# Softmax setup on the vector engine, and the edge-weight bias as a product with turned features

## The edit

Setup leaves GpSimd. The marks go on the vector engine before its first chunk; the selection array (now one compare of 128 x 7,272 in place of eight pairs of instructions) and the parts of w1 go there after its last chunk, before it reads the softmax sums; the bias parts go there at the end of phase 1. The destination-tile gathers start at chunk 6, one in every second chunk. In phase 1 the bias product of each tile goes; the gathered features of a step are turned by TensorE, copied to SBUF by ScalarE, and multiplied by the 16 x 16 bias (block diagonal in 128 x 128) into the PSUM of the turned messages. Later phases keep the bias product.

```diff
-        s_f, s_g = (within(extra + (2 + k) * T, T).bitcast(i32) for k in range(2))
+        s_f, s_g = (ends[:, k * T:(k + 1) * T].bitcast(i32) for k in range(2))
+        ps_xt = bank(7, RW + P)[:, RW:RW + P]
         def ps_out(p):
-            return bank(7, RW) if p == 1 else bank(5, RW)
+            return bank(7, CH)[:, 2 * RW:3 * RW] if p == 1 else bank(5, RW)
...
-            sp.wait_ge(start_made, 1)
-            sp.dma_start(start_d.rearrange("(p t) -> p t", p=P), start).then_inc(start_stored, 16)
             for dst_ap, src_ap in ((src_i, src_row), (prv_i, dst_before_row), (s_p, src_p),
                                    (last_sb[:, 0:1], dst_last), (last_sb[:, 1:2], dst_after)):
                 sp.dma_start(dst_ap, src_ap).then_inc(edges_loaded, 16)
+            sp.wait_ge(start_made, 1)
+            sp.dma_start(start_d.rearrange("(p t) -> p t", p=P), start).then_inc(start_stored, 16)
...
             sp.wait_ge(marks_stored, 16 * 2)
-            sp.wait_ge(sel_made, 1)
+            sp.wait_ge(groups_made, 1)
...
-            def side(c, b, r):
...
             def find_near(c, b, r):
-                if not (isinstance(c, int) and 22 <= c < 22 + HI):
+                if not (isinstance(c, int) and 6 <= c < 6 + 2 * HI and c % 2 == 0):
                     return
...
-            pipeline(pool, [(gather0, 0), (weigh, 4), (split_ef, 4), (side, 0), (find_near, 0)], lead=50)
+            pipeline(pool, [(gather0, 0), (weigh, 4), (split_ef, 4), (find_near, 0)], lead=58)
...
                         else:
                             pool.wait_ge(w_free, s_ * 2 + (halves_before(p) - 2))
+                            if p == 1:
+                                pool.wait_ge(xt_ready, s_ - 2)
...
+            def copy_xt(s_, h, b, r):
+                act.wait_ge(xt_ready, s_ + 1)
+                if started(s_, 2):
+                    act.wait_ge(scan_done, s_ - 1)
+                if started(s_, 3):
+                    act.wait_ge(in_ready, s_ - 2)
+                s.copy(xt[b], ps_xt).then_inc(xt_copied, 1)
...
-                    half_steps(act, [(gelu1, 0, None), (gelu2, 1, None), (store_h2, 2, None),
+                    half_steps(act, [(gelu1, 0, None), (gelu2, 1, None), (store_h2, 2, None), (copy_xt, 6, 0),
                                      (copy_y(p), 10, 0), (store_y(p), 11, 0)])
...
-                    te.transpose(ps_in, sent, ident).then_inc(in_ready, 1)
+                    if p == 1:
+                        pe.wait_ge(xt_copied, s_ + 1)
+                        te.matmul(ps_in, sent, ident, start=True, stop=False)
+                        te.matmul(ps_in, nw[:, W_EDGE, :], xt[b], start=False, stop=True).then_inc(in_ready, 1)
+                    else:
+                        te.transpose(ps_in, sent, ident).then_inc(in_ready, 1)
+
+                def turn_x(s_, h, b, r):
+                    pe.wait_ge(xg3_loaded[b], rows_in(1, r, b))
+                    pe.wait_ge(pick_done, s_ + 1)
+                    if started(s_, 1):
+                        pe.wait_ge(xt_copied, s_)
+                    if started(s_, 3):
+                        pe.wait_ge(scan_done, s_ - 2)
+                        pe.wait_ge(y_copied, s_ - 2)
+                    te.transpose(ps_xt, xg3[:, b, :], ident).then_inc(xt_ready, 1)
...
+                    if p == 1:
+                        pe.wait_ge(xt_copied, min(s_ + 3, S) if isinstance(s_, int) else s_ + 3)
                     te.transpose(ps_out(p), run[b], ident).then_inc(out_ready, 1)
...
-                        te.matmul(o, hb[q][:, k * P:(k + 1) * P], kw3_sb[:, :], start=True, stop=False)
-                        last = te.matmul(o, ones_low[:, :], bias_rows[:, 0, 0:W], start=False, stop=True)
+                        last = te.matmul(o, hb[q][:, k * P:(k + 1) * P], kw3_sb[:, :], start=True, stop=p == 1)
+                        if p > 1:
+                            last = te.matmul(o, ones_low[:, :], bias_rows[:, 0, 0:W], start=False, stop=True)
...
-                                    (turn_out, 10, 0), (turn_in, 8, 1)])
+                                    (turn_out, 10, 0), (turn_x, 4, 1), (turn_in, 8, 1)])
...
+            dve.wait_ge(edges_loaded, 16 * 5)
+            done(v.tensor_tensor(prv_i, row_i, prv_i, ALU.subtract), False)
+            done(v.tensor_scalar(end_f, src_i, float(GROUP * P), float(P), ALU.is_ge, ALU.mult), False)
+            done(v.tensor_scalar(key_f, src_i, float(2 * GROUP * P), float(P), ALU.is_ge, ALU.mult), False)
+            done(v.tensor_scalar(tmp_i, src_i, P - 1, None, ALU.bitwise_and))
+            done(v.tensor_scalar(keep_h, prv_i, 0.0, None, ALU.is_equal), False)
+            done(v.tensor_tensor(key_f, key_f, end_f, ALU.add))
+            done(v.tensor_tensor(key_h, key_f, tmp_i, ALU.add))
+            dve.sem_inc(marks_made, 1)
...
+            dve.sem_inc(groups_made, 1)
             dve.wait_ge(loaded, 16 * N_LOADS)
+            split([w1_p[:, k, :] for k in range(3)], w1_f[:, :])
+            for k in range(3):
+                done(v.tensor_scalar(w1_p[:, k, :], w1_p[:, k, :], part_row[k], None, ALU.mult))
+            done(v.tensor_tensor(w1_p[:, 0, :], w1_p[:, 0, :], w1_p[:, 1, :], ALU.add))
+            done(v.tensor_tensor(w1_sb[:, :], w1_p[:, 0, :], w1_p[:, 2, :], ALU.add))
+            dve.sem_inc(edge_weights_made, 1)
+            done(v.tensor_tensor(sel[:, :, :], places[:, :].unsqueeze(1).broadcast_to([P, T, GROUP]),
+                                 s_f.unsqueeze(2).broadcast_to([P, T, GROUP]), ALU.is_equal))
...
+                if p == 1:
+                    biases()
                 dve.wait_ge(agg_ready, p)
```

More of the change, by code:

```diff
@@ L36 @@
 L0, L1, L2, L3 = 0, 1, 1 + DEPTH, 3 + DEPTH
-W_ROOT, W_1A, W_1B, W_2A, W_2B, NWM = 0, 4, 5, 6, 7, 8
+W_ROOT, W_1A, W_1B, W_2A, W_2B, W_EDGE, NWM = 0, 4, 5, 6, 7, 8, 9
 B_ROOT, B_1A, B_1B, B_2A, B_2B, B_BIAS, B_GAMMA, B_BETA, NBR = 0, 4, 5, 6, 7, 8, 9, 10, 11
@@ L304, in gnn_resnorm @@
         xs_r = take(CH)
+        xt = [take(P) for _ in range(3)]
         yg, agg = take(NF), take(NF)
@@ L341, in gnn_resnorm @@
         edges_loaded, x_loaded = sem("edges_loaded"), sem("x_loaded")
-        zeroed, xn_made, consts_made = sem("zeroed"), sem("xn_made"), sem("consts_made")
+        zeroed, xn_made, edge_weights_made = sem("zeroed"), sem("xn_made"), sem("edge_weights_made")
         start_made, start_stored = sem("start_made"), sem("start_stored")
-        bits_made, marks_made, marks_stored, sel_made = sem("bits_made"), sem("marks_made"), sem("marks_stored"), sem("sel_made")
-        setup_chain, side_chain = sem("setup_chain"), sem("side_chain")
+        marks_made, marks_stored, groups_made = sem("marks_made"), sem("marks_stored"), sem("groups_made")
+        setup_chain = sem("setup_chain")
         lasts_made, masks_made, masks_by_act, found = sem("lasts_made"), sem("masks_made"), sem("masks_by_act"), sem("found")
@@ L356, in gnn_resnorm @@
         msg_ready = sem("msg_ready")
+        xt_ready, xt_copied = sem("xt_ready"), sem("xt_copied")
         in_ready, scan_done, out_ready, y_copied = sem("in_ready"), sem("scan_done"), sem("out_ready"), sem("y_copied")
@@ L453, in load_others @@
                     sp.dma_start(y_d[EP:EP + 1, :], spare[:, W:W + F]).then_inc(zero_rows_stored, 16)
-                if c == 8:
-                    sp.wait_ge(marks_made, 2)
+                if c == 1:
+                    sp.wait_ge(marks_made, 1)
                     sp.dma_start(keep_d.rearrange("(p t) -> p t", p=P), keep_h).then_inc(marks_stored, 16)
@@ L540, in _ @@
         def _(pool):
[L541 to L553, removed]
             def gather0(c, b, r):
@@ L592, in split_ef, with find_near @@
                 g.tensor_tensor(ef_p[2], ef_f, ef_p[1], ALU.subtract).then_inc(ef_made, 1)
-            def side(c, b, r):
-                if not isinstance(c, int):
+            def find_near(c, b, r):
+                if not (isinstance(c, int) and 6 <= c < 6 + 2 * HI and c % 2 == 0):
                     return
[L597 to L603, removed]
-                if c == 6:
[L605 to L646, removed]
@@ L648, in find_near @@
-            def find_near(c, b, r):
-                if not (isinstance(c, int) and 22 <= c < 22 + HI):
-                    return
-                if c == 22:
+                if c == 6:
                     pool.wait_ge(marks_stored, 16 * 2)
                     pool.wait_ge(base_made, 1)
-                h = c - 22
+                h = (c - 6) // 2
                 pool.indirect_dma_start(near[:, h, :], None, dst_tile,
                                         bass.IndirectOffsetOnAxis(ap=tile_of[:, h:h + 1], axis=0)).then_inc(near_loaded[h * FIND // HI], 16)
-            pipeline(pool, [(gather0, 0), (weigh, 4), (split_ef, 4), (side, 0), (find_near, 0)], lead=50)
+            pipeline(pool, [(gather0, 0), (weigh, 4), (split_ef, 4), (find_near, 0)], lead=58)
@@ L913, in _ @@
             pe.wait_ge(loaded, 16 * N_LOADS)
```

(33 more changed lines are left out.)

## What the kernel has to compute

```python
# L0: per edge and per (i, o), a softmax over the edges of one destination
e1 = (efeat @ W_msg + b_msg).reshape(E, 16, 16) * feat[src][:, :, None]
e2 = (efeat @ W_attn + b_attn).reshape(E, 16, 16) * feat[src][:, :, None]
attn = exp(e2 - segment_max(e2, dst)[dst]); attn /= segment_sum(attn, dst)[dst]
x = layernorm(x + segment_sum(e1 * attn, dst).sum(axis=1))
# L1: edge network, then four passes
h = gelu(gelu(edge_attr @ kW1 + kb1) @ kW2 + kb2)
w = (h @ kW3 + kb3).reshape(E, 16, 16)
for i in range(4):
    msg = einsum('ei,eio->eo', nodes[src], w)
    nodes = gelu(segment_sum(msg, dst) * inv_deg + nodes @ root_W[i] + root_b[i])
```

## The kernel as it stood

| what | before |
|---|---|
| median of 3 runs | 6840.03 us |
| the profiled execution: time, span | 6844.13 us, 6842.3 us |
| mean granted TensorE clock, share of full speed | 0.918 |
| busy, share of the span | PE 82%, DVE 87%, POOL 73%, ACT 45% |
| 100 to 200 us: DVE, POOL busy | 61.65, 88.86 us of 100 |
| 400 to 600 us: DVE, POOL busy | 185.82, 173.93 us of 200 |
| 600 to 1000 us: DVE, POOL busy | 392.07, 321.50 us of 400 |
| 2400 to 2550 us (p = 1): PE, DVE busy; granted clock | 150.00, 112.97 us of 150; 1.00 |
| DVE on 128 x 808: L1137, L1071 | 0.57, 1.00 us |

### One profiled run, no edit

The page is one execution under the profiler, slowest core; times in us unless marked ns, Lnnn a source line. Parts: engine busy times, 40 slices in busy tenths (PEclk is TensorE's granted clock), DMA queues, the critical chain, the costliest instruction groups (busy, mean ns, idle before and its releaser), DMA issues. The chain is left out here.

```text
span 6842.3 us, 149994 instructions
## 1 busy us (share of the span) xinstructions
PE 5576.6 (82%) x42499; PEld 4018.6 (59%) x42499; DVE 5966.8 (87%) x6901; ACT 3076.0 (45%) x5200; POOL 5025.5 (73%) x4657
## 2 busy tenths in 40 slices
PE   5567776767676599997999799979997996968885
PEld 3333333334343366664888588858886896955553
DVE  6799999999999777775999799979997996959996
ACT  4455666666666433332444344435443000015553
POOL 8888777777777566665777677767776776767775
PEclk8788889898989799998999899989998998979998
DMA  4344444454545433332444344434443332322221
GB/s 127 111 140 150 156 162 157 160 159 159 160 158 161 118 99 100 99 99 74 117 117 117 85 113 117 117 84 115 117 118 83 76 78 54 78 43 52 53 52 35
DMA packets 821079, 747.15 MB, mean 109 GB/s; under 512 B 307526, under 2 KB 568513, under 8 KB 820732
## 3 DMA queue, kind: packets, MB, share of 16 engines
q1 hardware_dynamic: 447868, 346.07, 19.2%
q10 hardware_dynamic: 237552, 311.17, 13.0%
q0 software_dynamic: 135568, 88.78, 8.1%
HBM read 427.63 MB, written 317.85 MB: 109 GB/s over the span
## 5 line engine op out<-in xcount | busy, mean ns | idle before, releaser
L679 POOL DMA_INDIRECT xg<-node_table,idx x3166 | 3018.0, 953 | 1181.4 <-issue 867.1
L992 PE MATMUL psum<-kw_sb,arena 128*128 128x256 f32 x6464 | 1802.5, 381 | 0.0
L944 PE MATMUL psum<-arena 128*128 128x144 bf16 x22410 | 1531.1, 228 | 188.5 <-ACT arena L810 121.3
L944 PEld LDWEIGHTS psum<-arena 128*128 128x128 bf16 x22410 | 1448.8, 98 | 295.3 <-issue 240.4
L1320 DVE TENSOR_REDUCE arena<-arena 128x64 f32<-128x1024 f32 x1010 | 1222.1, 1210 | 204.3 <-PE psum L962 203.9
L1311 DVE TENSOR_TENSOR arena<-psum,xg 128x1024 f32<-128x1024 f32 x1010 | 1225.3, 1213 | 94.3 <-PE psum L993 57.5
L562 POOL DMA_INDIRECT xg<-in_x_rep,idx x808 | 1094.1, 1354 | 258.4 <-issue 220.0
L992 PEld LDWEIGHTS psum<-kw_sb,arena 128*128 128x128 f32 x6464 | 993.7, 192 | 384.1 <-issue 96.6
L1151 DVE TENSOR_TENSOR_SCAN arena<-arena 128x1026 f32<-128x1026 f32 x404 | 948.3, 2385 | 99.9 <-POOL arena L573 99.5
L880 PE MATMUL psum<-arena,wa_sb 128*128 128x512 f32 x808 | 577.0, 854 | 488.9 <-DVE arena L1124 486.2
L819 ACT COPY arena<-psum 128x128 f32<-128x128 f32 x707 | 185.9, 263 | 1676.5 <-PE psum L969 1639.6
(11 more groups left out here) (211 smaller groups left out, 6174.4 us busy)
## 6 DMA issues: line engine op xcount, KB each, us to landing
softmax_sums<-arena ACTq DMA_DIRECT2D x202, 1024.0 KB, 5.8
arena<-edge_hidden SPq DMA_DIRECT2D x606, 256.0 KB
arena<-start_mask SPq DMA_DIRECT2D x202, 256.0 KB, 3.8
edge_hidden<-arena ACTq DMA_DIRECT2D x202, 256.0 KB
xg<-node_table,idx POOLq DMA_INDIRECT x3166
running_sums<-arena ACTq DMA_DIRECT2D x707, 64.0 KB
arena<-src_key SPq DMA_DIRECT2D x404, 96.0 KB
arena<-ef_parts SPq DMA_DIRECT2D x1212, 21.0 KB
```

The lines of the kernel that those rows point to most:

```text
L679: pool.indirect_dma_start(xg3[:, b, k * F:(k + 1) * F], None, tables[p], bass.IndirectOffsetOnAxis(ap=idx3[:, b, k:k + 1], axis=0)).then_i ...
L944: last = te.matmul(ps_g(p, b, k), hot[b][:, (j * m + k) * P:(j * m + k + 1) * P], xs[part][:, j * GF:(j + 1) * GF], start=(j == 0 and part ...
L992: te.matmul(o, hb[q][:, k * P:(k + 1) * P], kw3_sb[:, :], start=True, stop=False)
```

## Timing with the edit

Change in run time: -2.5%.

The changed kernel took 6670.49 us (median of 4 runs, 6666.77 to 6672.24) against 6839.73 us before: a ratio of 0.9751, 95% interval 0.9734 to 0.9768.

A forecast was written before the change was run, and what follows sets the result against it. The prediction took the softmax opening to be held by the vector engine's waits for GpSimd, and the first edge phase to be bound by TensorE: 6840 - 95 - 42 + 7 + 4 = 6714 us, range 6685 to 6770.

The forecast's parts named there:

- GpSimd's lateness in the softmax layer: Softmax opening: setup between GpSimd's gathers makes the vector engine's second scan wait, 87.6 us idle in the first 450 us.
- the bias products of TensorE: First edge phase, bound by TensorE: eight bias products per step, 0.11 us each, hold it 0.88 us.
- the opening of the softmax layer: Softmax layer's first 450 us: some 80 of 87.6 us waiting and about 15 of 26 us slower scans saved, minus 95.
- The selection array: Softmax opening: building it between GpSimd's gathers is 31.3 us in L644; the change takes it off GpSimd.
- The start: Before the first chunk: moved work costs the vector engine about 5 us, waiting for earlier loads some 2: plus 7.
- The layer's end: End of the softmax layer: about 14 us of moved work against 12.6 us waiting for ScalarE's first guess: plus 4.
- with contention: Layer's end: the words attached to the plus 4 us, with no separate size or mechanism given.
- Phase 1: First edge phase: 0.88 us of bias products out, 0.42 in, net 0.46 us over 101 steps, 46 us; taken as 42.
- The feared round trip through ScalarE: First edge phase: turned features through one PSUM tile might stall TensorE 2 us per step, 202 us, giving about 6915; slower 0.03.
- The bias parts at the phase's end: End of the first phase: their moved work was to hide behind the 25 gathers of range ends.

## Looking back

### Why the prediction was wrong

The forecast was faster, 6714 us with 6685 to 6770; measured were 6670.5. GpSimd's lateness in the softmax layer and the bias products of TensorE, which it named, were at work. The step that failed is the term for the opening of the softmax layer, minus 95 us forecast and minus 142 measured: mis-sized by 47 us.

**The main cause of the outcome.** From chunk 3 to chunk 44 GpSimd had more work for a chunk than fits into the vector engine's 10.35 us, and part of that work was waiting: GpSimd and the vector engine exclude each other when the vector instruction reads two arrays from SBUF. With the setup gone and the 25 gathers of destination tiles spread out, the vector engine's second scans no longer wait for GpSimd (99.5 us before), and the same 404 scans are busy 905.5 us in place of 948.3. That is some 142 us, and the chunk starts of the two traces give 142.1.

**The opening, minus 95 forecast, minus 142 measured.** The forecast read the wait (87.6 us) and the slower scans (26 us) in the first 450 us, and took 80 and 15 of them, giving no reason for what it left. Both deductions were wrong: with GpSimd free nothing was left of either. That is 18 of the 47 us. The window was wrong too: the loss went on to 633 us, 12 us more of waiting and 17 us more of slow scans. In that stretch only the tile gathers are left of GpSimd's extra work, one a chunk up to chunk 46. The forecast mentioned that the change spreads them, but had no term for them past 450 us. Put back one a chunk into the changed kernel, they cost 29.4 us (6699.85 us): 12.0 us of waiting and 17.6 us of slow scans.

**The selection array counted as its own length only.** The forecast took 31.3 us for building it, one of its two instructions. With it alone moved off GpSimd in the kernel before, the chunks were 50 us shorter and the whole kernel 42.9 us (6798.39 us), for three reasons: its other half is 14.7 us, the scans beside it were slow (17 us less busy time with it gone; one scan took 3.92 us for 2.29), and GpSimd enters the next chunks with a lead. The marks and the parts of the weights were not moved by themselves; by difference of the chunk starts they are worth some 59 us up to chunk 12.

**The start, plus 7 forecast, plus 7.6 measured.** Near in sum, less so in parts. The moved marks take 5 us, as forecast. The vector engine waits 10.4 us for the five edge loads where it had waited 6.6 us for another load, 3.8 us more against 2 forecast. The first chunk starts 8.7 us later, and 1.1 us of it is regained before the second.

**The layer's end, plus 4 forecast, plus 10.2 measured.** The forecast set 14 us of moved work against 12.6 us of waiting for ScalarE's first guess. The work was 15.4 us: the selection compare 7.73 (7.6 forecast), the small ones 7.6 (6 forecast). The 12.6 us were misread: they are five waits, one before each group of sums, and only 8.9 us stand before the first. The moved work filled them, which leaves 2.9 us. The other 7.3 are a new wait, for the second group of sums, and the forecast's "with contention" said nothing of it. The compare held one of GpSimd's sum gathers for 8.46 us, and the loads of the keep mask, now released by the vector engine at the same moment, kept the DMA engines busy (share 1.03). With the compare's small input in PSUM the gather took 0.95 us and the end was 0.3 us shorter, no more than two traces of the same code differ; with the mask loads later, 2.1 us; with both, 7.3 us. The Trainium skill, page SBUF — State Buffer, section Who interferes with whom, states the exclusion for a GpSimd instruction that reads SBUF, and infers that a tensor_tensor leaves a DMA issued by GpSimd alone; here the compare, a tensor_tensor, held the gather for 8.46 us against 0.95.

**Phase 1, minus 42 forecast, minus 39 measured, minus 42.3 for this part alone (6799.04 us).** Right in size and reason. TensorE was never idle, a bias product cost 0.11 us, and what came in costs 0.45 us a step (0.42 forecast). The feared round trip through ScalarE did not stall it: steps are 7.99 us apart, 8.43 before. The bias parts at the phase's end did not hide wholly: three of the gathers that end it took 1.7 us beside them in place of 0.94.

**The rest.** About 10 us of the profiled difference lie in the later phases, whose code is unchanged; over eight kernels they spread by as much, so nothing is made of them.

### What to carry to other kernels

Read a waiting group over the whole stretch in which it waits, not in a round window, and add what the slowed instructions of the group cost beyond their own length elsewhere. Where an engine's load is near the period of the stage, one more instruction per period can cost more than its length: here a gather of 0.98 us in every chunk made the chunks 12.0 us in place of 10.35, and in every second chunk it cost nothing. Spreading work is a change of its own and deserves its own term. Before work is moved into a wait, look whether it is one wait or the sum of several. Work moved into a wait can also lengthen it: ask which engine's gathers and whose loads run in it, and try the remedies together before one is dropped as useless.

### What the runs showed of the hardware

A vector instruction with both inputs in SBUF (a scan of 1,026 columns, a compare of 7,272) keeps an indirect gather issued by GpSimd from ending until it has ended itself: 2.44 and 8.46 us in place of 0.95. With nine values of one input moved to PSUM (float32 there, int32 before) the compare still takes 7.73 us and the gather 0.95. It works both ways: a GpSimd subtraction of 909 columns that began first made a scan of 2.29 us last 3.92. In the profile the waiting counts as busy time, so a busy engine may be a waiting one; it shows in the mean of a group, 2,746 ns for the scan in the first 450 us against 2,279 in the changed kernel.

Two arrays are not the only case. Before the first chunk of the changed kernel, beside vector instructions that read one array and one value per partition from SBUF and write bfloat16, two gathers took 3.25 and 3.29 us (the first is shown, after the four vector instructions):

```profile
22.77 7.39 DVE L1051 TENSOR_SCALAR arena<-arena,last_f 128x3200 bf16<-128x3200 f32 x4
23.43 3.25 POOL L552 DMA_INDIRECT xg<-in_x_rep,idx  x1 [0.30 <-issue]
```

A moved semaphore moves what hangs on it: the mask loads waited for one that went with the setup, and their 1.6 MB ran in the one stretch where the gathers needed the DMA engines.
